# Edge layout without doubles, unchecked scatters for the first 156 columns, and the last waits on the sync engine

## The chip, the cores and the metric

One core of a Trainium2 chip. The metric is the device time of one execution in microseconds, the median of three runs.

## The reference, cut to what matters

```python
h = relu(layernorm(x))                                  # x: 100000 nodes x 64
z = concat([h[dst], h[src], edge_attr], axis=1)         # 25000 edges, sorted by dst
signal = softplus(batchnorm(z @ W_core.T + b_core))     # statistics over all 25000 edges
gate = sigmoid(batchnorm(z @ W_filter.T + b_filter))
out = x + h + segment_sum(gate * signal, dst)           # 100000 x 64
```

## The kernel before

The 25000 edges lie as 128 partitions of 196 columns (tiles of 128 edges); since 128 x 196 is 25088, the last partition starts 88 edges early and those doubles are masked. A turn is four tiles, and there are 49 turns. Pass one gathers both end rows of every edge by indirect DMA from GpSimd (392 gathers), multiplies them with the weights, takes the batch norm's statistics, and beside that computes x + h for all nodes. Pass two applies the batch norm, gate and softplus, sums runs of equal dst along each partition, and scatters the value of every run's last edge to `out` by indirect DMA (195 scatters); the rows of all other edges have an index out of bounds, which the bounds check drops. The last tile is combined across partitions and added by one more indirect DMA. The gathers run through a ring of four turns, and so do the scatters. Between the passes stands a seam: the statistics must be complete before the first value.

Of the kernel before, what the change touches and what calls it, by code (L numbers as in the profile page):

```python
# [98 lines left out]
def gnn_layer(nc, x, src, dst, edge_attr, w_filter, b_filter, g_filter, be_filter,  # L99
# [7 lines left out]
    DUP = P * EDGE_COLS - E  # L107
    SPLIT = TURNS - 5
    FIRST = (G - 1) * P
    HEAD = 2  # L110
    EARLY = E - 2 * G * P
# [7 lines left out]
    assert D == 64 and C == P and EDGE_COLS % G == 0 and TURNS % RING == 1 and DUP < EDGE_COLS  # L119
    assert 0 < REST <= P and DUP % G == 0 and DUP < SPLIT * G and EARLY % 2 == 0  # L120

    PA = (P - 1) // 16 * 16
# [3 lines left out]
    edge_rows = edge_attr[0:(P - 1) * EDGE_COLS, :].rearrange("(p t) d -> p t d", p=P - 1)  # L126
    edge_last = edge_attr[E - EDGE_COLS:E, :].rearrange("(p t) d -> p t d", p=1)

    ctx = ExitStack()
    with ctx:  # L130
# [23 lines left out]
        dst_once = sb("dst_once", [P, EDGE_COLS], I32)  # L154
        dst_next = sb("dst_next", [P, EDGE_COLS], I32)
# [31 lines left out]
        stats = sb("stats", [P, TURNS - 1, 6])  # L187
# [59 lines left out]
        pads_set = sem("pads_set")  # L247
        w_turned = sem("w_turned")
# [98 lines left out]
        CONST_LOADED = 16 * (6 + 6 + 6)  # L347
        IDX_LOADED = 16 * 3
        CONST_MADE = 11


        def load_index(eng, k, table, loaded):
            rows = table[0:(P - 1) * EDGE_COLS].rearrange("(p t) -> p t", p=P - 1)
            eng.dma_start(idx[0:PA, k, 0:EDGE_COLS], rows[0:PA, :]).then_inc(loaded, 16)
            eng.dma_start(idx[PA:P - 1, k, 0:EDGE_COLS], rows[PA:P - 1, :]).then_inc(loaded, 16)
            eng.dma_start(idx[P - 1:P, k, 0:EDGE_COLS],
                          table[E - EDGE_COLS:E].rearrange("(p t) -> p t", p=1)).then_inc(loaded, 16)

        @block.sync
        def _(sp):  # L360
            load_index(sp, 0, dst, idx_loaded)

            def loads(t):
                if t.within(NODE_TURNS):
                    rows = R_LAST if t.is_number(NODE_TURNS - 1) else R

                    wait_turn(sp, y_ready, t.back(RING), PIECES)
                    sp.dma_start(nodes[:, t.j, 0:rows, :], x_rows[:, bass.ds(t.at(R), rows), :]).then_inc(
                        nodes_loaded[t.j], 16)
# [15 lines left out]
            def store_kept(t):  # L385
                if not t.within(TURNS):
                    return
                wait_turn(sp, y_kept, t)
                sp.dma_start(y_keep[:, bass.ds(t.at(G * P), G * P)], keep_t[:, t.j % 2, :]).then_inc(
                    keep_stored[t.j], 16)  # L390

            def load_kept(t):
                wait_turn(sp, keep_turned, t.back(RING))
                sp.dma_start(kept[0:D, t.j, 0:G * P], y_keep[:, bass.ds(t.at(G * P), G * P)]).then_inc(
# [9 lines left out]
            def small_loads():  # L404
# [10 lines left out]
                rows = dst[0:(P - 1) * EDGE_COLS].rearrange("(p t) -> p t", p=P - 1)  # L415
                after = dst[1:(P - 1) * EDGE_COLS + 1].rearrange("(p t) -> p t", p=P - 1)
                for d, s in ((dst_once, rows), (dst_next, after)):
                    sp.dma_start(d[0:PA, :], s[0:PA, :]).then_inc(const_loaded, 16)
                    sp.dma_start(d[PA:P - 1, :], s[PA:P - 1, :]).then_inc(const_loaded, 16)
                sp.dma_start(dst_once[P - 1:P, DUP:EDGE_COLS],  # L420
                             dst[E - EDGE_COLS + DUP:E].rearrange("(p t) -> p t", p=1)).then_inc(const_loaded, 16)
                sp.dma_start(dst_next[P - 1:P, 0:EDGE_COLS - 1],
                             dst[E - EDGE_COLS + 1:E].rearrange("(p t) -> p t", p=1)).then_inc(const_loaded, 16)
# [21 lines left out]

        @block.gpsimd
        def _(pool):
            nc.gpsimd.memset(idx[:, :, EDGE_COLS:], 0).then_inc(pads_set, 1)
            nc.gpsimd.memset(dst_once[:], int(BIG)).then_inc(pads_set, 1)
            nc.gpsimd.memset(dst_next[:], int(BIG)).then_inc(pads_set, 1)  # L450
# [7 lines left out]
            pool.wait_ge(mean_cleared, 1)  # L458
# [3 lines left out]
            pool.wait_ge(const_made, 8)  # L462
# [7 lines left out]
            def gathers(t):  # L470
# [9 lines left out]
                for tile in range(G):  # L480
                    landed = end_gathered if t.is_number(TURNS - 1) and tile == G - 1 else gathered[t.j]
                    for side in range(2):
                        if t.is_number(0) and tile == 0 and side == 1:
                            pool.wait_ge(src_loaded, IDX_LOADED)
                        at = t.j * G + tile
                        index = idx[:, side, at:at + 1] if early else gather_idx[:, t.j, side, tile:tile + 1]
                        pool.indirect_dma_start(  # L487
                            out=ends[:, t.j, tile, side, :], out_offset=None, in_=x,
# [22 lines left out]
            def scatter(t):  # L511

                wait_turn(pool, sidx_staged, t)
# [18 lines left out]
            pool.wait_ge(runs_ready, 1)  # L532
            falls_seen = pool.value_load(unsorted[0:1, 0:1], min_val=0, max_val=E)  # L533
# [15 lines left out]
            pool.wait_ge(tail["added"], 16)  # L549
# [3 lines left out]
        def _(act):  # L553
# [5 lines left out]
            load_index(act, 1, src, src_loaded)  # L559
# [100 lines left out]
            first, end = slice(0, FIRST), slice(FIRST, G * P)  # L660
# [9 lines left out]
            nc.scalar.copy(ends_t[:, b, end], end_turned_ps[:, 0:P]).then_inc(end_copied, 1)  # L670
# [4 lines left out]
            nc.scalar.activation(ends_sq[:, end], end_centred_ps[:, 0:P], ACT.Square).then_inc(end_squared, 1)  # L675
# [3 lines left out]
            nc.scalar.activation(ends_ln[:, end], end_var_ps[:, 0:P], ACT.Ln, bias=eps[:], scale=1.0).then_inc(end_ln, 1)  # L679
# [7 lines left out]
            nc.scalar.activation(pre[:, last_pre + FIRST:last_pre + G * P], end_pre_ps[:, 0:P], ACT.Identity,  # L687
# [62 lines left out]
        def _(pe):  # L750
# [18 lines left out]
            def turn_edges(t):  # L769
# [3 lines left out]
                wait_slot(pe, edges_loaded, t, 3)  # L773
# [79 lines left out]
            first, end = slice(0, FIRST), slice(FIRST, G * P)  # L853
# [11 lines left out]
            for tile in range(G - 1):  # L865
# [11 lines left out]
            nc.tensor.transpose(end_turned_ps[:, 0:P], ends[:, last.j, G - 1].rearrange("p s d -> p (s d)"),  # L877
                                ident[:]).then_inc(end_turned, 1)
# [5 lines left out]
            nc.tensor.matmul(end_centred_ps[:, 0:P], centre_of[:], ends_t[:, b, end], start=True, stop=True).then_inc(  # L884
                end_centred, 1)
            wait_turn(pe, pre_copied, late)
            nc.tensor.matmul(end_pre_ps[:, 0:P], wt_edge[:, 1, :], edge_t[:, last.j, 1], start=True, stop=False)
            pe.wait_ge(end_squared, 1)
            nc.tensor.matmul(end_var_ps[:, 0:P], mean_of[:], ends_sq[:, end], start=True, stop=True).then_inc(end_var, 1)
# [4 lines left out]
            nc.tensor.matmul(end_pre_ps[:, 0:P], wt_nodes[:], ends_h[:, b, end], start=False, stop=True).then_inc(  # L894
# [12 lines left out]
            def turn_kept(t):  # L907
# [3 lines left out]
                for tile in range(G):  # L911
# [20 lines left out]
            with pe.If(pe.value_load(unsorted[0:1, 0:1], min_val=0, max_val=E)):  # L932
                with pe.Fori(0, EDGE_COLS - 1) as t:
                    combine(each, pe.snap(t + 1))
# [4 lines left out]
        def _(dve):  # L939
# [13 lines left out]

            dve.wait_ge(const_loaded, CONST_LOADED)
            dve.wait_ge(idx_loaded, IDX_LOADED)
            dve.wait_ge(const_made, CONST_MADE)
# [3 lines left out]
            linked(V.tensor_tensor(same[:], dst_next[:], dst_once[:], ALU.is_equal))  # L960
            linked(V.tensor_copy(dst_f[:], dst_once[:]))
            dve.wait_ge(falls_summed, 1)
            linked(V.tensor_scalar(is_sorted[:], k_ps[:, 0:1], 0.0, None, ALU.is_equal))
            linked(V.tensor_copy(unsorted[:], k_ps[:, 0:1]))
            linked(V.tensor_scalar(goes_on[:, 1:EDGE_COLS], same[:, 0:EDGE_COLS - 1], is_sorted[:], None, ALU.mult))

            linked(V.tensor_scalar(falls[:], same[:], -1.0, 1.0, ALU.mult, ALU.add))
            linked(V.tensor_scalar(same[:], falls[:], is_sorted[:], -BIG, ALU.mult, ALU.mult))
            V.scalar_tensor_tensor(run_idx[:], same[:], BIG, dst_f[:], ALU.add, ALU.add).then_inc(runs_ready, 1)
# [104 lines left out]
            def count_stats(t):  # L1074
# [5 lines left out]
                cols = pre[:, bass.ds(t.at(G * P), G * P)].rearrange("c (t p) -> c t p", t=G)  # L1080
                if not isinstance(t.i, int) or t.at(1) < SPLIT:
# [196 lines left out]
```

## Time and profile before

| what | value |
|---|---|
| median of 3 runs | 774.56 us (773.62 to 774.77) |
| profiled execution | 774.48 us, its span 772.8 us |
| GpSimd busy | 566.9 us (73%) |
| VectorE busy | 559.6 us (72%) |
| ScalarE busy | 388.0 us (50%) |
| TensorE busy (matmul) | 376.7 us (49%) |
| first and last start of a gather | 4.2 and 492.7 us |
| first and last start of a scatter to `out` (line 525) | 508.6 and 758.4 us |

The span is the stretch that the profile covers, from the first to the last record. Busy time counts only the instructions themselves; the time an engine stands between two of them is listed as idle, with what ended it. "issue" is idle time for which the profile shows no releaser.

### The profile page before, as it was taken

The page shows a single profiled execution, that of the slowest core. Times are in us where ns is not written, and L with a number is a line of the kernel's source. Part 1 is how long each engine was busy: PE and PEld are TensorE (multiplying, and loading weights), DVE is VectorE, ACT ScalarE, POOL GpSimd, SP SyncE. Part 2 cuts the span into 40 slices and gives each one's busy share as a digit, 9 for nine tenths or more (in the row PEclk, how much of TensorE's full clock was granted, in tenths as well). Part 3 has the DMA queues.
Part 4 walks back from the last instruction along what each step waited for, and adds up shares of the span by engine and source line. Part 5 has one row for each costly group of instructions (what it writes and reads, how often), then busy time and mean ns, then how long its engine had stood idle before and what let it go on. Part 6 is the DMA issues. An engine that isn't in the chain of part 4 may idle for free. (4 is left out here: it accounts for less than half of the span.)

```text
span 772.8 us, 8839 instructions
## 1 busy us (share of the span) xinstructions
PE 376.7 (49%) x1191; PEld 225.6 (29%) x1191; DVE 559.6 (72%) x1194; ACT 388.0 (50%) x885; POOL 566.9 (73%) x608
## 2 busy tenths in 40 slices
PE   0655555556665556555654566754333333333300
PEld 0333333333333333333332333433222222222200
DVE  0899989999998989999889898575554455445530
ACT  1455445555545444454445554587555655565510
POOL 7777777777777777777777777457777777777773
PEclk9988888888888867888789888955555555555555
DMA  5255555555554555555555543311111111111000
GB/s 149 73 176 163 171 168 170 168 170 167 167 170 149 156 163 166 158 166 164 161 169 169 168 139 111 93 51 60 43 50 50 50 43 50 50 49 43 30 23 11
DMA packets 49547, 89.66 MB, mean 116 GB/s; under 512 B 15169, under 2 KB 24111, under 8 KB 49536
## 3 DMA queue, kind: packets, MB, share of 16 engines
q1 hardware_dynamic: 30416, 70.91, 28.1%
q0 software_dynamic: 18960, 18.54, 9.6%
q10 hardware_dynamic: 160, 0.10, 0.0%
q14 instruction: 9, 0.07, 0.0%
q8 instruction: 2, 0.03, 0.0%
HBM read 51.82 MB, written 38.45 MB: 117 GB/s over the span
## 5 line engine op out<-in xcount | busy, mean ns | idle before, releaser
L487 POOL DMA_INDIRECT ends<-in_x,gather_idx x360 | 339.8, 944 | 109.7 <-issue 109.7
L525 POOL DMA_INDIRECT out<-edge,scatter_idx x195 | 191.7, 983 | 72.9 <-issue 46.0
L789 PE MATMUL turned_ps<-ident,ends 128*128 128x128 f32 x192 | 41.8, 358 | 183.8 <-DMA ends<-in_x,gather_idx 176.8
L630 ACT ACTIVATE node_ln<-node_var,eps 128x17 f32<-128x17 f32 x46 | 14.3, 310 | 161.3 <-DVE node_var L1011 161.3
L789 PEld LDWEIGHTS turned_ps<-ident,ends 128*128 128x128 f32 x192 | 27.3, 178 | 193.6 <-issue 150.9
L1045 DVE SCALAR_TENSOR_TENSOR row_ps<-node_y,row_ps 128x448 f32<-128x448 f32 x138 | 74.5, 540 | 12.2
L806 PE MATMUL var_ps<-ends_sq,mean_of 128*128 128x512 f32 x96 | 79.6, 927 | 2.7 <-ACT ends_sq L622 2.7
L1200 DVE COPY scatter_idx<-run_idx 128x4 int32 (+1 forms) x48 | 8.3, 172 | 94.7 <-DMA out<-edge,scatter_idx 94.7
L904 PE MATMUL turned_ps<-ident,ends_t 128*128 128x128 f32 x194 | 53.9, 434 | 46.9 <-ACT ends_t L706 41.9
L1054 DVE TENSOR_TENSOR node_y<-row_ps,nodes 128x448 f32<-128x448 f32 x138 | 73.5, 532 | 3.2
L811 PE MATMUL pre_ps<-edge_t,wt_edge 128*128 128x256 f32 x192 | 74.7, 531 | 0.8 <-ACT pre L607 0.8
L811 PEld LDWEIGHTS pre_ps<-edge_t,wt_edge 128*128 128x128 f32 x192 | 55.4, 289 | 49.3 <-issue 41.2
L1215 DVE SCALAR_TENSOR_TENSOR run<-run,goes_now,pre_ps 128x64 f32<-128x64 f32 x194 | 54.5, 281 | 15.0 <-DVE pre_ps L1204 9.5
L701 ACT COPY pre<-run 128x256 f32 (+1 forms) x49 | 19.7, 402 | 90.6 <-DVE run L1215 90.6
L1004 DVE SCALAR_TENSOR_TENSOR node_y<-row_ps,nodes 128x1088 f32<-128x1088 f32 x46 | 59.4, 1291 | 1.7
L1011 DVE TENSOR_REDUCE node_var<-node_sq 128x17 f32<-128x1088 f32 x46 | 58.9, 1281 | 1.3 <-ACT node_sq L615 1.2
L997 DVE TENSOR_REDUCE row_ps<-nodes 128x17 f32<-128x1088 f32 x46 | 59.1, 1285 | 0.0
L825 PE MATMUL pre_ps<-ends_h,wt_nodes 128*128 128x512 f32 x96 | 58.9, 700 | 0.0
L607 ACT ACTIVATE pre<-pre_ps,bias 128x512 f32 (+1 forms) x48 | 32.9, 686 | 49.9 <-PE pre_ps L825 49.7
L1063 DVE SCALAR_TENSOR_TENSOR ends_h<-centred_ps,ends_rstd 128x512 f32<-128x512 f32 x48 | 33.2, 691 | 28.3 <-ACT ends_rstd L599 27.8
L798 PE MATMUL centred_ps<-ends_t,centre_of 128*128 128x512 f32 x96 | 51.0, 614 | 3.1 <-ACT ends_t L587 2.9
L615 ACT ACTIVATE node_sq<-node_y 128x1088 f32<-128x1088 f32 x46 | 50.6, 1100 | 3.4 <-DVE node_y L1004 3.4
(172 smaller groups left out, 745.9 us busy)
## 6 DMA issues: line engine op xcount, KB each, us to landing
nodes<-in_x SPq DMA_DIRECT2D x45, 544.0 KB, 5.3
out<-node_y SPq DMA_DIRECT2D x45, 544.0 KB, 3.0
y_keep<-keep_t SPq DMA_DIRECT2D x49, 128.0 KB, 2.3
nodes<-y_keep SPq DMA_DIRECT2D x49, 128.0 KB, 2.6
ends<-in_x,gather_idx POOLq DMA_INDIRECT x360, 2.4
edge<-in_edge_attr SPq DMA_DIRECT2D x49, 112.0 KB
out<-edge,scatter_idx POOLq DMA_INDIRECT x195, 2.1
edge<-in_edge_attr SPq DMA_DIRECT2D x49, 15.0 KB
```

The source lines that it names most:

```text
L487: pool.indirect_dma_start(out=ends[:, t.j, tile, side, :], out_offset=None, in_=x, in_offset=bass.IndirectOffsetOnAxis(ap=index, axis=0),) ...
L525: pool.indirect_dma_start(out=out, out_offset=bass.IndirectOffsetOnAxis(ap=scatter_idx[:, t.j, tile:tile + 1], axis=0), in_=value[:, t.j, ...
L789: last = nc.tensor.transpose(turned_ps[b][:, tile * P:(tile + 1) * P], ends[:, t.j, tile].rearrange("p s d -> p (s d)"), ident[:])
L806: nc.tensor.matmul(var_ps[:], mean_of[:], ends_sq[:], start=True, stop=True).then_inc(var_done, 1)
L811: nc.tensor.matmul(parts[:, half, pairs], wt_edge[:, half, :], edge_t[:, t.j, pairs], start=half == 0, stop=False)
L825: nc.tensor.matmul(pre_ps[:], wt_nodes[:], ends_h[:, t.j % 2, :], start=False, stop=True).then_inc(multiplied, 1)
L997: V.reduce_sum(node_sum, nodes[:, t.j], axis=AX_X).then_inc(node_summed, 1)
L1004: V.scalar_tensor_tensor(node_y[:, t.j], per_row(node_sum), -1.0 / D, nodes[:, t.j], ALU.mult, ALU.add).then_inc(node_centred, 1)
L1011: V.reduce_sum(node_var[:, t.j % 2, :], node_sq[:], axis=AX_X).then_inc(node_var_ready, 1)
L1045: V.scalar_tensor_tensor(node_h[:, 0:n], node_y[:, t.j, rows], 0.0, node_rstd[:, rows].unsqueeze(2).to_broadcast([P, n, D]), ALU.max, ALU. ...
L1054: V.tensor_tensor(node_y[:, t.j, rows], node_h[:, 0:rows.stop - rows.start], nodes[:, t.j, rows], ALU.add).then_inc(y_ready, 1)
L1215: V.scalar_tensor_tensor(run[:, t.j, tile, :], before, goes_now[:, t.j, tile:tile + 1], msg[:, tile, :], ALU.mult, ALU.add).then_inc(run_s ...
```

## The change

The edges lie as 40 partitions of 196 and 88 of 195, so none is held twice; the last tile has 40 edges. Loads of indices and edges are split at partition 40 and issued from two queues; the index of the missing last column is set first and then overwritten for 40 partitions. In the first 39 turns (156 columns) an edge that isn't the last of its run gets the index of a later row of its partition, which is written again afterwards, in place of an index out of bounds, and these scatters carry no bounds check. A scatter turn first waits for the turn two before. GpSimd waits for the last turn's scatters only where dst isn't sorted, and the wait for the last transfers is the sync engine's. If dst isn't sorted, runs are multiplied by zero (`is_sorted`).

```diff
+    LONG = E - P * (EDGE_COLS - 1)      # 40
+    END = EDGE_COLS - 1                 # 195
+    FREE = (TURNS - 10) * G             # 156
+    STEP = 10
-    EARLY = E - 2 * G * P
+    EARLY = (TURNS - 2) * G * P
...
+        def load_long(eng, k, table, loaded):
+            eng.dma_start(idx[0:LONG, k, 0:END], long_rows(table)[:, 0:END]).then_inc(loaded, 16)
+        def load_short(eng, k, table, loaded):
+            eng.dma_start(idx[LONG:P, k, 0:END], short_rows(table)).then_inc(loaded, 16)
         @block.sync
-            load_index(sp, 0, dst, idx_loaded)
+            load_short(sp, 0, dst, idx_loaded)
...
-                    for d, s in ((edge[0:PA], edge_rows[0:PA]), (edge[PA:P - 1], edge_rows[PA:P - 1]),
-                                 (edge[P - 1:P], edge_last)):
-                        sp.dma_start(d[:, t.j, :, :], s[:, bass.ds(t.at(G), G), :]).then_inc(edges_loaded[t.j], 16)
+                    sp.dma_start(edge[0:LONG, t.j], edge_long[:, bass.ds(t.at(G), G), :]).then_inc(
+                        edges_loaded[t.j], 16)
+                    tiles = G - 1 if t.is_number(TURNS - 1) else G
+                    sp.dma_start(edge[LONG:P, t.j, 0:tiles, :],
+                                 edge_short[:, bass.ds(t.at(G), tiles), :]).then_inc(edges_loaded[t.j], 16)
...
+            last = Turn(sp, 0, TURNS - 1)
+            for n in range(1, RING):
+                wait_slot(sp, scattered, last.back(n), G)
+            sp.wait_ge(scattered[last.j], last.count(16 * G) - 16)
+            sp.wait_ge(tail["added"], 16)
...
         @block.gpsimd
             def scatter(t):
+                wait_slot(pool, scattered, t.back(2), G)
                 wait_turn(pool, sidx_staged, t)
...
-                    pool.indirect_dma_start(
-                        out=out, out_offset=bass.IndirectOffsetOnAxis(ap=scatter_idx[:, t.j, tile:tile + 1], axis=0),
-                        in_=value[:, t.j, tile, :], in_offset=None, bounds_check=last_row,
-                        oob_is_err=False).then_inc(scattered[t.j], 16)
-            run_turns(pool, scatter, TURNS, TURNS)
+                    index = bass.IndirectOffsetOnAxis(ap=scatter_idx[:, t.j, tile:tile + 1], axis=0)
+                    if isinstance(t.i, int) and not t.within(FREE // G):
+                        pool.indirect_dma_start(
+                            out=out, out_offset=index, in_=value[:, t.j, tile, :], in_offset=None,
+                            bounds_check=last_row, oob_is_err=False).then_inc(scattered[t.j], 16)
+                    else:
+                        pool.indirect_dma_start(
+                            out=out, out_offset=index, in_=value[:, t.j, tile, :],
+                            in_offset=None).then_inc(scattered[t.j], 16)
+            run_turns(pool, scatter, FREE // G, TURNS)
...
             for n in range(1, RING):
                 wait_slot(pool, scattered, end.back(n), G)
-            pool.wait_ge(scattered[end.j], end.count(16 * G) - 16)
             with pool.If(falls_seen):
+                pool.wait_ge(scattered[end.j], end.count(16 * G) - 16)
...
             add_rows(total[:], once_idx[:]).then_inc(tail["added"], 16)
-            pool.wait_ge(tail["added"], 16)
         @block.scalar
-            load_index(act, 1, src, src_loaded)
+            load_long(act, 0, dst, idx_loaded)
+            load_short(act, 1, src, src_loaded)
+            load_long(act, 1, src, src_loaded)
...
-            first, end = slice(0, FIRST), slice(FIRST, G * P)
+            first, end = slice(0, FIRST), slice(FIRST, FIRST + LONG)
...
         @block.vector
-            linked(V.tensor_tensor(falls[:], dst_next[:], idx[:, 0, 0:EDGE_COLS], ALU.is_lt))
-            V.reduce_sum(nfalls[:], falls[:], axis=AX_X).then_inc(falls_ready, 1)
+            V.tensor_tensor(falls[:, 0:END], row_after, row, ALU.is_lt)
+            linked(V.tensor_tensor(falls[:, END:EDGE_COLS], next_first[:], idx[:, 0, END:EDGE_COLS], ALU.is_lt))
+            V.tensor_tensor(long_run[:, 0:1], idx[:, 0, END - G:END - G + 1], idx[:, 0, END:EDGE_COLS], ALU.is_equal)
+            V.tensor_tensor(long_run[:, 1:2], idx[:, 0, 0:1], idx[:, 0, END - G:END - G + 1], ALU.is_equal)
+            linked(V.reduce_sum(nfalls[:], falls[:], axis=AX_X))
+            linked(V.tensor_tensor(nfalls[:], nfalls[:], long_run[:, 0:1], ALU.add))
+            V.tensor_tensor(nfalls[:], nfalls[:], long_run[:, 1:2], ALU.add).then_inc(falls_ready, 1)
...
+            for j in range(G):
+                far = 2 * G + j * STEP
+                V.tensor_tensor(target[:, j::G], idx[:, 0, far:far + FREE - G + 1:G], idx[:, 0, j:FREE:G], ALU.subtract)
...
+            linked(V.tensor_tensor(target[:], target[:], goes_on[:, 1:FREE + 1], ALU.mult))
+            V.tensor_tensor(run_idx[:, 0:FREE], target[:], idx[:, 0, 0:FREE], ALU.add)
...
-                cols = pre[:, bass.ds(t.at(G * P), G * P)].rearrange("c (t p) -> c t p", t=G)
-                if not isinstance(t.i, int) or t.at(1) < SPLIT:
-                    V.bn_stats(stats[:, bass.ds(t.at(1), 1), :], cols[:, :, 0:P - 1]).then_inc(counted, 1)
+                V.bn_stats(stats[:, bass.ds(t.at(1), 1), :], pre[:, bass.ds(t.at(G * P), G * P)]).then_inc(counted, 1)
...
-            last_cols = pre[:].rearrange("c (t p) -> c t p", p=P)[:, DUP:SPLIT * G, P - 1]
-            linked(V.bn_stats(stats[:, TURNS - 2, :], last_cols))
...
-                V.tensor_tensor(value[:, t.j, tiles], run[:, t.j, tiles],
-                                kept_ps[b][:, 0:G * D].rearrange("p (t d) -> p t d", t=G)[:, tiles],
-                                ALU.add).then_inc(value_ready, 1)
+                V.scalar_tensor_tensor(value[:, t.j, tiles], run[:, t.j, tiles], is_sorted[:],
+                                       kept_ps[b][:, 0:G * D].rearrange("p (t d) -> p t d", t=G)[:, tiles], ALU.mult,
+                                       ALU.add).then_inc(value_ready, 1)
```

## Rows read from the trace of the kernel before

**Rows 1.** Groups by line, GpSimd, 490 to 773 us: count | busy us, mean ns | idle.
```profile
L525 POOL DMA_INDIRECT out<-edge,scatter_idx x195 | 191.7, 983 | 72.9 <-issue 46.0 <-DVE edge L1186 13.8 <-DVE scatter_idx L1200 12.5
L487 POOL DMA_INDIRECT ends<-in_x,gather_idx x3 | 2.8, 943 | 0.9 <-issue 0.9
L507 POOL DMA_INDIRECT out<-total,once_idx x1 | 1.6, 1600 | 2.2 <-issue 2.2
L499 POOL DMA_INDIRECT out<-rest,rest_idx x1 | 0.9, 912 | 0.3 <-issue 0.3
```

**Rows 2.** Timeline, 600 to 606 us: start us, length us, engine, line, [idle before].
```profile
602.30 0.17 DVE L1200 COPY scatter_idx<-run_idx 128x4 int32 x1 [2.22 <-DMA out<-edge,scatter_idx]
```

**Rows 3.** Timeline, first gather, and ScalarE at the seam.
```profile
4.24 1.15 POOL L487 DMA_INDIRECT ends<-in_x,idx  x1 [0.94 <-DMA idx<-in_dst]
...
497.97 0.28 ACT L675 ACTIVATE ends_sq<-centred_ps 128x128 f32<-128x128 f32 x1
498.15 0.51 ACT L677 ACTIVATE ends_rstd<-ends_ln 128x384 f32<-128x384 f32 x1
```

More of the change, by code:

```diff
@@ L118, in gnn_layer, with long_rows, short_rows @@
     PIECES = -(-R // PIECE)
-    assert D == 64 and C == P and EDGE_COLS % G == 0 and TURNS % RING == 1 and DUP < EDGE_COLS
-    assert 0 < REST <= P and DUP % G == 0 and DUP < SPLIT * G and EARLY % 2 == 0
-    PA = (P - 1) // 16 * 16
+    assert D == 64 and C == P and EDGE_COLS % G == 0 and TURNS % RING == 1 and 0 < LONG < P and LONG % 2 == 0
+    assert 0 < REST <= P and FREE - G + 2 * G + (G - 1) * STEP < END - G
     x_rows = x[0:P * NODE_ROWS, :].rearrange("(p r) d -> p r d", p=P)
     out_rows = out[0:P * NODE_ROWS, :].rearrange("(p r) d -> p r d", p=P)
-    edge_rows = edge_attr[0:(P - 1) * EDGE_COLS, :].rearrange("(p t) d -> p t d", p=P - 1)
-    edge_last = edge_attr[E - EDGE_COLS:E, :].rearrange("(p t) d -> p t d", p=1)
+    def long_rows(table):
+        return table[0:LONG * EDGE_COLS].rearrange("(p t) -> p t", p=LONG)
+    def short_rows(table):
+        return table[LONG * EDGE_COLS:E].rearrange("(p t) -> p t", p=P - LONG)
+    edge_long = edge_attr[0:LONG * EDGE_COLS, :].rearrange("(p t) d -> p t d", p=LONG)
+    edge_short = edge_attr[LONG * EDGE_COLS:E, :].rearrange("(p t) d -> p t d", p=P - LONG)
     ctx = ExitStack()
@@ L153, in gnn_layer @@
         gather_idx = sb("gather_idx", [P, RING, 2, G], I32)
-        dst_once = sb("dst_once", [P, EDGE_COLS], I32)
-        dst_next = sb("dst_next", [P, EDGE_COLS], I32)
+        next_first = sb("next_first", [P, 1], I32)
+        real = sb("real", [P, 1])
+        long_run = sb("long_run", [P, 2])
+        target = sb("target", [P, FREE])
         same = sb("same", [P, EDGE_COLS])
@@ L186, in gnn_layer @@
         keep_t = sb("keep_t", [D, 2, G * P])
-        stats = sb("stats", [P, TURNS - 1, 6])
+        stats = sb("stats", [P, TURNS - 2, 6])
         last_stats = sb("last_stats", [P, 4, 6])
@@ L247, in gnn_layer @@
         pads_set = sem("pads_set")
+        ends_set = sem("ends_set")
         w_turned = sem("w_turned")
@@ L346, in gnn_layer @@
         LATE = TURNS - 2
[L347 to L357, printed above, removed]
+        CONST_LOADED = 16 * (6 + 6 + 2 + 2)
+        IDX_LOADED = 16 * 2
+        CONST_MADE = 12
+        def load_long(eng, k, table, loaded):
+            eng.dma_start(idx[0:LONG, k, 0:END], long_rows(table)[:, 0:END]).then_inc(loaded, 16)
+        def load_short(eng, k, table, loaded):
+            eng.dma_start(idx[LONG:P, k, 0:END], short_rows(table)).then_inc(loaded, 16)
         @block.sync
         def _(sp):
-            load_index(sp, 0, dst, idx_loaded)
+            load_short(sp, 0, dst, idx_loaded)
             def loads(t):
@@ L388, in store_kept @@
                 wait_turn(sp, y_kept, t)
-                sp.dma_start(y_keep[:, bass.ds(t.at(G * P), G * P)], keep_t[:, t.j % 2, :]).then_inc(
+                edges = FIRST if t.is_number(TURNS - 1) else G * P
+                sp.dma_start(y_keep[:, bass.ds(t.at(G * P), edges)], keep_t[:, t.j % 2, 0:edges]).then_inc(
                     keep_stored[t.j], 16)
@@ L393, in load_kept @@
                 wait_turn(sp, keep_turned, t.back(RING))
-                sp.dma_start(kept[0:D, t.j, 0:G * P], y_keep[:, bass.ds(t.at(G * P), G * P)]).then_inc(
+                edges = FIRST if t.is_number(TURNS - 1) else G * P
+                sp.dma_start(kept[0:D, t.j, 0:edges], y_keep[:, bass.ds(t.at(G * P), edges)]).then_inc(
                     keep_loaded[t.j], 16)
@@ L414, in small_loads @@
                 sp.wait_ge(pads_set, 3)
[L415 to L423, printed above, removed]
+                sp.dma_start(next_first[0:LONG, :],
+                             dst[EDGE_COLS:(LONG + 1) * EDGE_COLS].rearrange("(p t) -> p t", p=LONG)[:, 0:1],
+                             allow_slow_non_contiguous=True).then_inc(const_loaded, 16)
+                sp.dma_start(next_first[LONG:P - 1, :], short_rows(dst)[1:P - LONG, 0:1],
+                             allow_slow_non_contiguous=True).then_inc(const_loaded, 16)
+                sp.wait_ge(ends_set, 1)
+                for k, table in enumerate((dst, src)):
+                    sp.dma_start(idx[0:LONG, k, END:EDGE_COLS], long_rows(table)[:, END:EDGE_COLS],
+                                 allow_slow_non_contiguous=True).then_inc(const_loaded, 16)
             run_turns(sp, turn, LOOPED, TURNS + RING - 2)
@@ L448, in _ @@
             nc.gpsimd.memset(idx[:, :, EDGE_COLS:], 0).then_inc(pads_set, 1)
-            nc.gpsimd.memset(dst_once[:], int(BIG)).then_inc(pads_set, 1)
-            nc.gpsimd.memset(dst_next[:], int(BIG)).then_inc(pads_set, 1)
+            nc.gpsimd.memset(next_first[:], int(BIG)).then_inc(pads_set, 1)
+            nc.gpsimd.memset(pre[:, (TURNS - 1) * G * P + FIRST + LONG:], 0.0).then_inc(pads_set, 1)
+            nc.gpsimd.memset(real[:], 0.0).then_inc(mean_cleared, 1)
             nc.gpsimd.memset(ident[:], 0.0).then_inc(const_made, 1)
@@ L457, in _ @@
             nc.gpsimd.memset(mean_of[:], 0.0).then_inc(mean_cleared, 1)
-            pool.wait_ge(mean_cleared, 1)
+            pool.wait_ge(mean_cleared, 2)
+            nc.gpsimd.memset(real[0:LONG, :], 1.0).then_inc(const_made, 1)
             for half in range(2):
@@ L485, in gathers @@
                         at = t.j * G + tile
-                        index = idx[:, side, at:at + 1] if early else gather_idx[:, t.j, side, tile:tile + 1]
+                        rows = LONG if landed is end_gathered else P
+                        index = idx[:, side, at:at + 1] if early else gather_idx[0:rows, t.j, side, tile:tile + 1]
                         pool.indirect_dma_start(
-                            out=ends[:, t.j, tile, side, :], out_offset=None, in_=x,
+                            out=ends[0:rows, t.j, tile, side, :], out_offset=None, in_=x,
                             in_offset=bass.IndirectOffsetOnAxis(ap=index, axis=0),
@@ L669, in _ @@
             act.wait_ge(end_turned, 1)
-            nc.scalar.copy(ends_t[:, b, end], end_turned_ps[:, 0:P]).then_inc(end_copied, 1)
+            nc.scalar.copy(ends_t[:, b, end], end_turned_ps[:, 0:LONG]).then_inc(end_copied, 1)
             wait_turn(act, h_ready, last.back(2))
@@ L674, in _ @@
             act.wait_ge(end_centred, 1)
-            nc.scalar.activation(ends_sq[:, end], end_centred_ps[:, 0:P], ACT.Square).then_inc(end_squared, 1)
+            nc.scalar.activation(ends_sq[:, end], end_centred_ps[:, 0:LONG], ACT.Square).then_inc(end_squared, 1)
             wait_turn(act, ln_ready, last)
@@ L678, in _ @@
             act.wait_ge(end_var, 1)
-            nc.scalar.activation(ends_ln[:, end], end_var_ps[:, 0:P], ACT.Ln, bias=eps[:], scale=1.0).then_inc(end_ln, 1)
+            nc.scalar.activation(ends_ln[:, end], end_var_ps[:, 0:LONG], ACT.Ln, bias=eps[:], scale=1.0).then_inc(end_ln, 1)
             act.wait_ge(end_ln, 1)
@@ L772, in turn_edges @@
                 wait_turn(pe, edge_copied, t.back(1))
-                wait_slot(pe, edges_loaded, t, 3)
+                wait_slot(pe, edges_loaded, t, 2)
                 pe.sem_inc(pe_waited, 1)
@@ L849, in _ @@
             centre(late)
-            first, end = slice(0, FIRST), slice(FIRST, G * P)
+            first, end = slice(0, FIRST), slice(FIRST, FIRST + LONG)
             b = last.j % 2
@@ L876, in _ @@
             pe.wait_ge(end_gathered, 2 * 16)
-            nc.tensor.transpose(end_turned_ps[:, 0:P], ends[:, last.j, G - 1].rearrange("p s d -> p (s d)"),
-                                ident[:]).then_inc(end_turned, 1)
+            nc.tensor.transpose(end_turned_ps[:, 0:LONG], ends[0:LONG, last.j, G - 1].rearrange("p s d -> p (s d)"),
+                                ident[0:LONG, 0:LONG]).then_inc(end_turned, 1)
             wait_turn(pe, ln_ready, late)
@@ L883, in _ @@
             pe.wait_ge(end_copied, 1)
-            nc.tensor.matmul(end_centred_ps[:, 0:P], centre_of[:], ends_t[:, b, end], start=True, stop=True).then_inc(
+            nc.tensor.matmul(end_centred_ps[:, 0:LONG], centre_of[:], ends_t[:, b, end], start=True, stop=True).then_inc(
                 end_centred, 1)
             wait_turn(pe, pre_copied, late)
-            nc.tensor.matmul(end_pre_ps[:, 0:P], wt_edge[:, 1, :], edge_t[:, last.j, 1], start=True, stop=False)
+            nc.tensor.matmul(end_pre_ps[:, 0:LONG], wt_edge[:, 1, :], edge_t[:, last.j, 1, 0:LONG], start=True,
+                             stop=False)
             pe.wait_ge(end_squared, 1)
-            nc.tensor.matmul(end_var_ps[:, 0:P], mean_of[:], ends_sq[:, end], start=True, stop=True).then_inc(end_var, 1)
+            nc.tensor.matmul(end_var_ps[:, 0:LONG], mean_of[:], ends_sq[:, end], start=True, stop=True).then_inc(end_var, 1)
             wait_turn(pe, h_ready, last)
@@ L893, in _ @@
             pe.wait_ge(end_h, 1)
-            nc.tensor.matmul(end_pre_ps[:, 0:P], wt_nodes[:], ends_h[:, b, end], start=False, stop=True).then_inc(
+            nc.tensor.matmul(end_pre_ps[:, 0:LONG], wt_nodes[:], ends_h[:, b, end], start=False, stop=True).then_inc(
                 end_multiplied, 1)
@@ L910, in turn_kept @@
                 pe.sem_inc(pe_waited, 1)
-                for tile in range(G):
+                for tile in range(G - 1 if t.is_number(TURNS - 1) else G):
                     last = nc.tensor.transpose(kept_ps[t.j % 2][:, tile * D:(tile + 1) * D],
@@ L959, in _ @@
-            V.reduce_sum(nfalls[:], falls[:], axis=AX_X).then_inc(falls_ready, 1)
-            linked(V.tensor_tensor(same[:], dst_next[:], dst_once[:], ALU.is_equal))
-            linked(V.tensor_copy(dst_f[:], dst_once[:]))
+            dve.wait_ge(const_loaded, CONST_LOADED)
+            row, row_after = idx[:, 0, 0:END], idx[:, 0, 1:EDGE_COLS]
+            V.tensor_tensor(falls[:, 0:END], row_after, row, ALU.is_lt)
+            linked(V.tensor_tensor(falls[:, END:EDGE_COLS], next_first[:], idx[:, 0, END:EDGE_COLS], ALU.is_lt))
@@ new lines, in _ @@
+            V.tensor_tensor(long_run[:, 0:1], idx[:, 0, END - G:END - G + 1], idx[:, 0, END:EDGE_COLS], ALU.is_equal)
[3 more added lines that the diff above has]
+            V.tensor_tensor(nfalls[:], nfalls[:], long_run[:, 1:2], ALU.add).then_inc(falls_ready, 1)
+            V.memset(same[:, END:EDGE_COLS], 0.0)
@@ L962, in _ @@
+            V.tensor_tensor(same[:, 0:END], row_after, row, ALU.is_equal)
+            V.tensor_copy(dst_f[:], idx[:, 0, 0:EDGE_COLS])
+            for j in range(G):
+                far = 2 * G + j * STEP
+                V.tensor_tensor(target[:, j::G], idx[:, 0, far:far + FREE - G + 1:G], idx[:, 0, j:FREE:G], ALU.subtract)
             dve.wait_ge(falls_summed, 1)
-            linked(V.tensor_scalar(is_sorted[:], k_ps[:, 0:1], 0.0, None, ALU.is_equal))
+            V.tensor_scalar(is_sorted[:], k_ps[:, 0:1], 0.0, None, ALU.is_equal)
@@ L964, in _ @@
             linked(V.tensor_copy(unsorted[:], k_ps[:, 0:1]))
[L965 to L969, printed above, removed]
+            linked(V.tensor_scalar(goes_on[:, 1:EDGE_COLS], same[:, 0:END], is_sorted[:], None, ALU.mult))
@@ new lines, in _ @@
+            linked(V.tensor_tensor(target[:], target[:], goes_on[:, 1:FREE + 1], ALU.mult))
+            V.tensor_tensor(run_idx[:, 0:FREE], target[:], idx[:, 0, 0:FREE], ALU.add)
+            late = slice(FREE, EDGE_COLS)
+            linked(V.tensor_scalar(falls[:, late], same[:, late], -1.0, 1.0, ALU.mult, ALU.add))
+            linked(V.tensor_scalar(same[:, late], falls[:, late], is_sorted[:], -BIG, ALU.mult, ALU.mult))
+            V.scalar_tensor_tensor(run_idx[:, late], same[:, late], BIG, dst_f[:, late], ALU.add, ALU.add).then_inc(
+                runs_ready, 1)
@@ L1126, in _ @@
             V.bn_stats(last_stats[:, 3, :], pre[:, late.at(G * P):late.at(G * P) + G * P]).then_inc(counted, 1)
-            first, end = slice(0, FIRST), slice(FIRST, G * P)
+            first, end = slice(0, FIRST), slice(FIRST, FIRST + LONG)
             b = last.j % 2
@@ L1135, in _ @@
             dve.wait_ge(end_rstd, 1)
-            V.scalar_tensor_tensor(ends_h[:, b, end], end_centred_ps[:, 0:P], 0.0, ends_rstd[:, b, end], ALU.max,
+            V.scalar_tensor_tensor(ends_h[:, b, end], end_centred_ps[:, 0:LONG], 0.0, ends_rstd[:, b, end], ALU.max,
                                    ALU.mult).then_inc(end_h, 1)
@@ L1139, in _ @@
             wait_turn(dve, h_ready, last)
-            V.tensor_tensor(keep_t[:, b, first], turned_ps[b][0:D, first], ends_h[0:D, b, first], ALU.add)
-            dve.wait_ge(end_h, 1)
-            V.tensor_tensor(keep_t[:, b, end], end_turned_ps[0:D, 0:P], ends_h[0:D, b, end], ALU.add).then_inc(y_kept, 1)
+            V.tensor_tensor(keep_t[:, b, first], turned_ps[b][0:D, first], ends_h[0:D, b, first], ALU.add).then_inc(
+                y_kept, 1)
             wait_turn(dve, pre_copied, last)
@@ L1185, in _ @@
             dve.wait_ge(run_step, HEAD)
-            V.tensor_tensor(value[:, 0, head], run[:, 0, head, :],
-                            kept_ps[0][:, 0:HEAD * D].rearrange("p (t d) -> p t d", t=HEAD), ALU.add).then_inc(
-                head_value, 1)
+            V.scalar_tensor_tensor(value[:, 0, head], run[:, 0, head, :], is_sorted[:],
+                                   kept_ps[0][:, 0:HEAD * D].rearrange("p (t d) -> p t d", t=HEAD), ALU.mult,
+                                   ALU.add).then_inc(head_value, 1)
             def messages(t):
@@ L1203, in messages @@
                 wait_turn(dve, signal_ready, t)
+                if t.is_number(TURNS - 1):
+                    V.scalar_tensor_tensor(msg[:, G - 1], signal[:, G - 1], real[:], gate[:, b, G - 1], ALU.mult, ALU.mult)
+                    tiles = slice(0, G - 1)
                 V.tensor_tensor(msg[:, tiles], signal[:, tiles], gate[:, b, tiles], ALU.mult).then_inc(msg_ready, 1)
```

20 lines of the change are left out of this document (8 added, 12 removed).

## The prediction

> GpSimd's issuing of indirect DMAs bounds both passes. In pass two, 195 scatters start from 508.6 to 758.4 us, each 983 ns busy plus about 0.30 us idle "issue", a step of 1.28 us [rows 1]. VectorE sits idle 2.22 us per turn waiting for a scatter to land [rows 2], so it and ScalarE have room.
>
> The terms:
> 1. Unchecked scatters. A gather without a check takes 943 ns over 128 rows, a checked scatter 983 ns [rows 1]. I take the 40 ns as the price of the check; over 156 scatters that is 6.2 us. That the difference belongs to the check and not to the direction isn't shown by these rows; the checked 32-row scatter at 912 ns shows only that rows cost little. The rows now redirected instead of dropped go to DMA engines that are a tenth busy.
> 2. End. Between the last scatter and the add, GpSimd idles 2.2 us, mostly on the landing of the scatters. Without that wait, a value load, a branch and 0.3 us of issue remain: 1.6 us gained. Moving the final wait to the sync engine I count as nothing.
> 3. Start. The first gather waits 0.94 us on the third index load [rows 3]; two loads on two queues land earlier: 0.6 us.
> 4. Seam. ScalarE's rstd of the first 384 columns stands behind the square of the end tile [rows 3]; 40 columns instead of 128 give 0.4 us in all.
>
> Pass one keeps 392 gathers at the same step. VectorE's longer index preparation delays the consumers by about 1 us, which the ring of four turns (40 us of gathers) hides; dropping doubles from the statistics saves nothing on the path.
>
> Sum: 6.2 + 1.6 + 0.6 + 0.4 = 8.8 us, so 774.6 - 8.8 = 765.8 us.
>
> The strongest way to the other side: the new wait at the head of each scatter turn breaks the gap of 0.30 us; another 0.30 us in each of 49 turns is 14.7 us and ends at 780 us. If the check is free, the time is 772 us, still faster.
>
> I predict 765.8 us, range 762.5 to 770.5; faster by over 0.2% 0.93, within 0.2% 0.04, slower 0.03.

## The result and the profile after

| | median | profiled span |
|---|---|---|
| before | 774.56 us (5 runs, 773.62 to 775.45) | 772.8 us |
| after | 770.88 us (5 runs, 770.38 to 771.09) | 769.1 us |

The ratio is 0.9952, 95% interval 0.9938 to 0.9967: 3.7 us less, where 8.8 us less was forecast.

The groups of GpSimd in the trace after, by line and with shapes apart (count | busy us, mean ns | idle before, and what ended it), stand beside [rows 1]:

```profile
L512 POOL DMA_INDIRECT ends<-in_x,gather_idx x360 | 339.6, 943 | 109.7 <-issue 109.7
L558 POOL DMA_INDIRECT out<-edge,scatter_idx x156 | 151.2, 969 | 62.4 <-issue 35.4 <-DVE edge L1231 15.2 <-DVE scatter_idx L1245 11.6
L554 POOL DMA_INDIRECT out<-edge,scatter_idx x39 | 38.3, 983 | 11.9 <-issue 9.7 <-DVE scatter_idx L1245 2.1
L532 POOL DMA_INDIRECT out<-total,once_idx x1 | 1.6, 1607 | 0.3 <-issue 0.3
```

The scatters stand apart now: 156 without a check at 969 ns (line 558) and 39 with one at 983 ns (line 554). The add has 0.3 us of idle ahead of it instead of 2.2.

The timeline of GpSimd after, at the start, at the seam and at the end, stands beside the first line of [rows 3]; columns are start us, length us, engine, line, and in brackets the idle time before it and what ended it:

```profile
3.44 1.16 POOL L512 DMA_INDIRECT ends<-in_x,idx  x1 [0.35 <-DMA idx<-in_dst]
6.41 1.02 POOL L512 DMA_INDIRECT ends<-in_x,idx  x1 [1.81 <-DMA idx<-in_src]
...
493.39 0.92 POOL L512 DMA_INDIRECT ends<-in_x,gather_idx  x1 [0.30 <-issue]
...
510.72 1.01 POOL L558 DMA_INDIRECT out<-edge,scatter_idx  x1 [15.18 <-DVE edge L1231]
...
758.40 0.98 POOL L554 DMA_INDIRECT out<-edge,scatter_idx  x1 [0.30 <-issue]
759.69 1.61 POOL L532 DMA_INDIRECT out<-total,once_idx  x1 [0.30 <-issue]
```

The same places in the trace before, for the starts that are subtracted below:

```profile
5.70 0.96 POOL L487 DMA_INDIRECT ends<-in_x,idx  x1 [0.31 <-issue]
...
492.66 0.94 POOL L487 DMA_INDIRECT ends<-in_x,gather_idx  x1 [0.30 <-issue]
...
508.61 1.02 POOL L525 DMA_INDIRECT out<-edge,scatter_idx  x1 [13.79 <-DVE edge L1186]
...
758.42 0.98 POOL L525 DMA_INDIRECT out<-edge,scatter_idx  x1 [0.30 <-issue]
761.63 1.60 POOL L507 DMA_INDIRECT out<-total,once_idx  x1 [2.23 <-issue]
```

How the wait ahead of the add was made up before, from the chain of work that ended last (start us, length us, what); the DMA's time counts from the start of its scatter to its landing:

```profile
746.18 0.19 POOLq L533
...
758.42 2.16 DMA out<-edge,scatter_idx
...
760.89 0.74 issue
761.63 1.60 POOL out L507
```

The last scatter ends on GpSimd at 759.40 us and lands at 760.58, so 1.18 of the 2.23 us idle are the landing; the other 1.05 us are the branch and issue behind it. The value load (line 533) had run at 746.18 us, beside the scatters.

GpSimd issues its indirect DMAs at an even step, so six stretches between its starts and ends split the whole span:

| stretch | before | after | difference |
|---|---|---|---|
| span's start to the last gather's start | 492.66 | 493.39 | +0.73 |
| last gather to first scatter (the seam) | 15.95 | 17.33 | +1.38 |
| first to last scatter | 249.81 | 247.68 | -2.13 |
| last scatter to the add's start | 3.21 | 1.29 | -1.92 |
| add's start to its end | 1.60 | 1.61 | +0.01 |
| add's end to the span's end | 9.57 | 7.80 | -1.77 |
| sum | 772.8 | 769.1 | -3.70 |

What the checks bring (2.13 us), start and seam lose again in this pair of traces (0.73 + 1.38 us); what is left is the size of the end (1.92 + 1.77 us).

### The profile page after: what moved, and what is told of

The parts are those of the page before. It is cut to its first block and busy times, and to the rows that moved or that the text cites. A ratio compares the mean times of both kernels' runs of the same rounds, so it can differ in the third digit from the quotient of the medians.

```text
span 769.1 us, 8715 instructions
## 1 busy us (share of the span) xinstructions
PE 376.0 (49%) x1190; PEld 224.9 (29%) x1190; DVE 563.7 (73%) x1206; ACT 387.7 (50%) x885; POOL 564.5 (73%) x610
## 5 line engine op out<-in xcount | busy, mean ns | idle before, releaser
L558 POOL DMA_INDIRECT out<-edge,scatter_idx x156 | 151.2, 969 | 62.4 <-issue 35.4
L840 PE MATMUL var_ps<-ends_sq,mean_of 128*128 128x512 f32 x96 | 77.0, 898 | 1.0 <-ACT ends_sq L656 1.0
L859 PE MATMUL pre_ps<-ends_h,wt_nodes 128*128 128x512 f32 x96 | 60.6, 719 | 0.0
L1052 DVE TENSOR_REDUCE row_ps<-nodes 128x17 f32<-128x1088 f32 x46 | 59.1, 1285 | 0.0
```

The lines of the kernel that those rows point to most:

```text
L558: pool.indirect_dma_start(out=out, out_offset=index, in_=value[:, t.j, tile, :], in_offset=None).then_inc(scattered[t.j], 16)
L840: nc.tensor.matmul(var_ps[:], mean_of[:], ends_sq[:], start=True, stop=True).then_inc(var_done, 1)
L859: nc.tensor.matmul(pre_ps[:], wt_nodes[:], ends_h[:, t.j % 2, :], start=False, stop=True).then_inc(multiplied, 1)
L1052: V.reduce_sum(node_sum, nodes[:, t.j], axis=AX_X).then_inc(node_summed, 1)
```

## The experiments

In each, the times of the kernel before on the same chip are the base of the ratio. The first four ran on one chip, where the kernel after was not run unchanged, so a small difference from the kernel after is read from the traces and not from the medians.

### All scatters checked again

```diff
-                    if isinstance(t.i, int) and not t.within(FREE // G):
+                    if True:
                         pool.indirect_dma_start(... bounds_check=last_row, oob_is_err=False)
```

> The kernel after, with the bounds check put back on the 156 scatters that lost it; their indices stay in bounds, so the check drops nothing. Theory: the check costs 14 ns per scatter and nothing else of pass two changed. Expected: 983 ns mean for all 195, first to last scatter 249.8 us instead of 247.7, time 773.1 us (+2.2). Rival 1: the 14 ns came from the indices (no row is dropped any more), not from the check: 969 ns stay, time 770.9 us. Rival 2, from the prediction: the check costs 40 ns and something else new in the turn (the wait for the turn two before) eats 26 ns of it: then the scatters go to over 1000 ns, time about 777 us.

Measured: 772.81 us, before 775.23 us, ratio 0.9974 (0.9963 to 0.9985). Its group of scatters, and the first and the last of them:

```profile
L554 POOL DMA_INDIRECT out<-edge,scatter_idx x195 | 191.6, 983 | 73.6 <-issue 45.1 <-DVE edge L1231 14.5 <-DVE scatter_idx L1245 13.7
...
510.02 1.02 POOL L554 DMA_INDIRECT out<-edge,scatter_idx  x1 [14.52 <-DVE edge L1231]
...
759.73 0.98 POOL L554 DMA_INDIRECT out<-edge,scatter_idx  x1 [0.30 <-issue]
```

The scatters run from 510.02 to 759.73 us, 249.71 us. So the 14 ns are the check's and not the dropped rows': 983 ns with indices that are all in bounds, as with the ones that the check drops. The idle per scatter is the same 0.30 us with the new wait in the turn as without it (62.4 - 15.2 = 47.2 us over 155 in the kernel after, 72.9 - 13.8 = 59.1 us over 194 before), so that wait eats nothing. The median is near the 773.1 us expected, but the runs lie between 772.1 and 775.1 us, wider than the effect: the trace carries this verdict, not the total.

### All gathers checked

```diff
+            last_row = pool.snap(pool.to_reg(N - 1))
             def gathers(t):
...
                         pool.indirect_dma_start(
                             out=ends[0:rows, t.j, tile, side, :], out_offset=None, in_=x,
                             in_offset=bass.IndirectOffsetOnAxis(ap=index, axis=0),
+                            bounds_check=last_row, oob_is_err=False,
                         ).then_inc(landed, 16)
```

> The kernel after, with a bounds check that drops nothing added to all 392 gathers. The prediction took the whole difference of 40 ns between a gather and a checked scatter as the check's. Theory: the check costs 14 ns in either direction and the other 26 ns belong to the direction: gathers 957 ns, pass one 5.5 us longer, time 776.4 us. Rival: the check costs 40 ns in a gather: 983 ns, pass one 15.7 us longer, time 786.6 us. If pass one were not bound by the gathers' issue, the time would stay below either.

Measured: 790.16 us, ratio 1.0196 (1.0179 to 1.0212). The gathers, the last one, and the first scatter:

```profile
L514 POOL DMA_INDIRECT ends<-in_x,gather_idx x360 | 358.6, 996 | 109.7 <-issue 109.7
...
513.80 0.98 POOL L514 DMA_INDIRECT ends<-in_x,gather_idx  x1 [0.31 <-issue]
...
529.25 1.02 POOL L560 DMA_INDIRECT out<-edge,scatter_idx  x1 [13.24 <-DVE edge L1233]
```

Neither number held: a checked gather takes 996 ns, 53 ns more than an unchecked one, and the last gather starts 20.4 us later (513.80 against 493.39), which is 52 ns for each of the 391 ahead of it. The span grew by 18.4 us only, since this trace's seam took 529.25 - 513.80 = 15.45 us instead of 17.33. Two things follow. Pass one is bound by the gathers' issue, since nearly all of it comes through (53 ns on each of 391 would be 20.7 us). And the price of a check is not one number: 53 ns on a gather, 14 ns on a scatter. Unchecked, a scatter takes 26 ns more than a gather (969 and 943); checked, 13 ns less (983 and 996). What on GpSimd makes that difference was not tested.

### The final waits on GpSimd again

```diff
         @block.sync
-            for n in range(1, RING):
-                wait_slot(sp, scattered, last.back(n), G)
-            sp.wait_ge(scattered[last.j], last.count(16 * G) - 16)
-            sp.wait_ge(tail["added"], 16)
         @block.gpsimd
             add_rows(total[:], once_idx[:]).then_inc(tail["added"], 16)
+            pool.wait_ge(scattered[end.j], end.count(16 * G) - 16)
+            pool.wait_ge(tail["added"], 16)
```

> The kernel after, with the final waits (the last turn's scatters and the add) moved from the sync engine to GpSimd, behind the issue of the add. Theory: after the add's end the span went on for 9.6 us with the wait on GpSimd and 7.8 us with it on the sync engine, so the mover is who waits: expected 9.6 us again from the add's end to the span's end, time 772.7 us (+1.8). Rival: the tail became shorter because the add's own transfer or the block's end changed for another reason: 7.8 us stay, time 770.9 us.

Measured: 771.74 us, ratio 0.9951 (0.9938 to 0.9964). Seam and end of its timeline:

```profile
core 0 of [0], span 769.6 us
...
493.67 0.92 POOL L507 DMA_INDIRECT ends<-in_x,gather_idx  x1 [0.30 <-issue]
...
509.50 1.01 POOL L553 DMA_INDIRECT out<-edge,scatter_idx  x1 [13.68 <-DVE edge L1228]
...
757.03 0.98 POOL L549 DMA_INDIRECT out<-edge,scatter_idx  x1 [0.30 <-issue]
758.32 1.61 POOL L527 DMA_INDIRECT out<-total,once_idx  x1 [0.30 <-issue]
```

From the add's end (758.32 + 1.61 = 759.93) to the span's end are 9.7 us, as before the change (9.57) and not 7.80. In all three the add lands 3.1 or 3.2 us after its issue, so the transfer is the same and the length of the close depends on which engine stands in the wait. The expected +1.8 us did not show in the total: the ratio is the kernel after's own (0.9951 and 0.9952, each within 0.0015). In the profiled execution the shorter seam, 509.50 - 493.67 = 15.83 us instead of 17.33, makes up for it; for the other four executions that isn't shown. The stretch alone carries the verdict. It is the same in every trace: 7.78 to 7.87 us in the six with the sync engine in the last wait, 9.57 and 9.67 us in the two with GpSimd.

### The src index ahead of the node load

```diff
         @block.sync
             load_short(sp, 0, dst, idx_loaded)
+            load_short(sp, 1, src, src_loaded)
         @block.scalar
             load_long(act, 0, dst, idx_loaded)
-            load_short(act, 1, src, src_loaded)
             load_long(act, 1, src, src_loaded)
```

> The kernel after, with the load of the src index of the 88 short partitions issued by the sync engine right behind its dst load, ahead of its first node load, instead of by ScalarE. In the kernel after the second gather waited 1.8 us for the src index, which was issued behind the first 544 KB node load and landed 4 us later. Theory: the src index shares the DMA engines with that node load; put ahead of it, it lands by about 4.7 us, the second gather starts at 4.9 instead of 6.4 us, every later gather is 1.5 us earlier and the time is 769.4 us (-1.5). Rival: the start does not carry through to the end, since VectorE and not the gathers' issue sets pass one: the last gather starts at 493.4 us as in the kernel after, time 770.9 us. What TensorE's clock does at the seam is read beside it.

Measured: 769.26 us, ratio 0.9917 (0.9902 to 0.9931), the lowest of all. First in the kernel after, then in this one, the engine that waits for both src loads, and GpSimd:

```profile
1.32 0.36 SPq L378 DMA_DIRECT2D nodes<-in_x  x1
...
1.79 0.36 ACTq L364 DMA_DIRECT2D idx<-in_src  x1
...
6.25 0.17 DVE L992 COPY idx<-idx 128x2 int32<-128x2 int32 x1 [6.25 <-DMA idx<-in_src]
```

```profile
1.48 0.29 ACTq L364 DMA_DIRECT2D idx<-in_src  x1
1.66 0.36 SPq L379 DMA_DIRECT2D nodes<-in_x  x1
...
3.67 0.17 DVE L992 COPY idx<-idx 128x2 int32<-128x2 int32 x1 [3.67 <-DMA idx<-in_src]
4.94 0.95 POOL L513 DMA_INDIRECT ends<-in_x,idx  x1 [0.31 <-issue]
...
492.39 0.92 POOL L513 DMA_INDIRECT ends<-in_x,gather_idx  x1 [0.31 <-issue]
...
510.24 1.01 POOL L559 DMA_INDIRECT out<-edge,scatter_idx  x1 [15.70 <-DVE edge L1231]
```

The last src load is issued 0.31 us earlier and lands 2.6 us earlier. Two things changed for it: the 544 KB node load is no longer in front, and the other src load no longer shares its queue. No run separates them; but before the change all three src loads stood on one queue, the last issued at 2.01 us and ahead of the first node load (2.08 us), and the second gather did not wait for them. That speaks for the node load. The second gather starts at 4.94 instead of 6.41 us and waits for nothing. The last gather starts 1.0 us earlier; the other 0.5 us of the 1.47 went into gathers of 945 instead of 943 ns in this execution. So the start does carry through. The median, 2.5 us below that of the kernel with the waits on GpSimd on the same chip, goes the same way; the profiled execution was the slowest of the five, with a seam of 510.24 - 492.39 = 17.85 us.

### The kernel before with the end alone, and the kernel after beside it

The first takes only this part of the change into the kernel before:

```diff
         @block.sync
+            for n in range(1, RING):
+                wait_slot(sp, scattered, last.back(n), G)
+            sp.wait_ge(scattered[last.j], last.count(16 * G) - 16)
+            sp.wait_ge(tail["added"], 16)
         @block.gpsimd
-            pool.wait_ge(scattered[end.j], end.count(16 * G) - 16)
             with pool.If(falls_seen):
+                pool.wait_ge(scattered[end.j], end.count(16 * G) - 16)
...
-            pool.wait_ge(tail["added"], 16)
```

> The kernel before with the change's end alone: the wait for the last turn's scatters only where dst is unsorted, and the final waits on the sync engine; layout, index loads, checks and statistics as before. Theory: the end gives 1.9 us ahead of the add (idle 2.2 to 0.3 us) and 1.8 us behind it (9.6 to 7.8 us from the add's end to the span's end), 3.7 us in all, so this kernel takes 3.7 us less than the kernel before (ratio 0.9952), as much as the whole change. Rival, the prediction: the end is worth 1.6 us (ratio 0.998), since the place of the final wait is worth nothing, and the scatters without a check bring the rest.

The second is the kernel after, unchanged.

> The kernel after, unchanged, beside the kernel with the end alone. Theory: layout and checks together give as much back as they bring (2.2 us from the check; lost 0.7 us at the second gather, and at the seam anything from nothing to 2 us by TensorE's clock in that execution), so this one is within 1.5 us of the end alone. If TensorE's clock at the seam varies from execution to execution, this trace may show the three large matmuls of the last turn at full clock (0.9 us a pair), and then a seam of 15.8 us between the starts of the last gather and the first scatter instead of 17.3; if it is fixed by the kernel, 17.3 us again. Rival, the prediction: 5 us faster than the end alone.

Measured: before 774.23 us, the end alone 770.00 us, ratio 0.9949 (0.9935 to 0.9962); the kernel after 769.42 us, ratio 0.9939 (0.9926 to 0.9953). The end alone, then the kernel after in this run, at the second gather, seam and end:

```profile
core 0 of [0], span 767.9 us
...
5.26 0.96 POOL L493 DMA_INDIRECT ends<-in_x,idx  x1 [0.30 <-issue]
...
492.19 0.94 POOL L493 DMA_INDIRECT ends<-in_x,gather_idx  x1 [0.30 <-issue]
...
507.34 1.02 POOL L531 DMA_INDIRECT out<-edge,scatter_idx  x1 [12.99 <-DVE edge L1190]
...
757.16 0.98 POOL L531 DMA_INDIRECT out<-edge,scatter_idx  x1 [0.30 <-issue]
758.44 1.60 POOL L513 DMA_INDIRECT out<-total,once_idx  x1 [0.30 <-issue]
```

```profile
core 0 of [0], span 767.2 us
...
6.35 1.02 POOL L512 DMA_INDIRECT ends<-in_x,idx  x1 [1.75 <-DMA idx<-in_src]
...
493.38 0.91 POOL L512 DMA_INDIRECT ends<-in_x,gather_idx  x1 [0.30 <-issue]
...
508.89 1.01 POOL L558 DMA_INDIRECT out<-edge,scatter_idx  x1 [13.36 <-DVE edge L1231]
...
756.45 0.98 POOL L554 DMA_INDIRECT out<-edge,scatter_idx  x1 [0.30 <-issue]
757.74 1.61 POOL L532 DMA_INDIRECT out<-total,once_idx  x1 [0.31 <-issue]
```

With the end alone, 1.28 us lie between the last scatter and the add, and 7.86 us from the add's end (760.04) to the span's end, against 3.21 and 9.57 before: 1.93 + 1.71 = 3.6 us from the end, where the kernel after has 3.7. The rest of the gain is start and seam, which this kernel leaves unchanged and which vary by themselves: in its profile the last gather starts at 492.19 us and the seam takes 15.15 us, against 492.66 and 15.95 before. The whole change is 0.6 us below the end alone, with intervals that overlap. The two traces show what cancels: in the whole change the scatters take 2.3 us less (247.56 against 249.82), the last gather starts 1.2 us later and the seam takes 0.4 us more.

The seam of this second trace of the kernel after is 508.89 - 493.38 = 15.51 us, not 17.33. The large matmuls of the last turn show why. First the trace after, then this one: two stretches of 2 us (busy us and count of PE, PEld, DVE, ACT and POOL, then the granted clock, 1.00 being full, the DMA share and GB/s), and the matmuls of 512 and of 384 columns there (busy us of the pair, mean ns of one):

```profile
494.00:496.00 2.00, 1.28 (x3) 0.84 (x3) 0.39 (x3) 0.48 (x1) 1.24 (x2) 0.62 0.33 66
496.00:498.00 2.00, 2.00 (x4) 0.36 (x2) 0.00 (x0) 0.49 (x1) 0.00 (x0) 0.53 0.04 9
...
L859 PE MATMUL pre_ps<-ends_h,wt_nodes 128*128 128x512 f32 x2 | 1.9, 1050 | 0.0
L905 PE MATMUL centred_ps<-ends_t,centre_of 128*128 128x384 f32 x2 | 1.6, 914 | 0.7 <-ACT ends_t L698 0.7
```

```profile
494.00:496.00 2.00, 1.28 (x6) 0.69 (x5) 1.01 (x4) 0.53 (x2) 1.22 (x2) 1.00 0.04 5
496.00:498.00 2.00, 2.00 (x9) 0.80 (x7) 0.53 (x1) 1.37 (x4) 0.00 (x0) 1.00 0.30 70
...
L859 PE MATMUL pre_ps<-ends_h,wt_nodes 128*128 128x512 f32 x2 | 1.0, 592 | 0.0
...
L905 PE MATMUL centred_ps<-ends_t,centre_of 128*128 128x384 f32 x2 | 0.9, 524 | 0.7 <-ACT ends_t L698 0.7
```

The same kernel has its granted clock near the lower level (1.2 GHz) from 494 to 498 us in one execution and at full level (2.4 GHz) in the other. The pair of line 905 takes 0.7 us less there, the pair of line 859 0.9 us less and that of line 926 0.5 us less, one behind the other: about the 1.8 us between the seams. So the lower clock isn't fixed by the kernel. Whether the execution or the chip makes the difference isn't shown.

## Why the prediction was wrong

The kernel became 3.7 us faster (770.88 against 774.56 us) where 8.8 us were forecast, with a range that ended at 762.5 and 770.5 us. The direction was right, but not by the terms given: the check and the end were mis-sized, the start had the wrong sign, the seam's gain didn't show, and 1.8 of the 3.7 us came from a step that the sum had at nothing. The main cause of the measured gain is the end of the kernel and not the unchecked scatters. The kernel before with nothing but the new end took 770.0 us against 774.23 us, ratio 0.9949, and the whole change on the same chip 769.42 us, ratio 0.9939. The 2.1 us that the unchecked scatters did bring were used up at the start and the seam.

**The check, forecast 6.2 us, measured 2.1 us: the step that failed.** The prediction subtracted an unchecked gather (943 ns) from a checked scatter (983 ns) and took the 40 ns as the price of the check, for 156 scatters. It said itself that the direction might hold part of it, but kept the whole in the sum, and its other case set the check free altogether. The scatters without a check took 969 ns, and the first to last scatter 247.68 instead of 249.81 us. With the check put back on them, indices still all in bounds, they took 983 ns and 249.71 us from first to last. So the check costs a scatter 14 ns, dropped rows or not. With a check added to the gathers these went from 943 to 996 ns and the kernel to 790.16 us: there it costs 53 ns. A difference between two operations of different direction was no measure of the check in either.

**The end, forecast 1.6 us, measured 3.7 us.** That GpSimd no longer waits ahead of the add for the last scatters to land was foreseen, and gave 1.92 us. The prediction called the idle time mostly landing and left a value load and a branch in it. The value load had run 12 us before the last scatter, so it was never in that time; the last scatter landed 2.16 us after its start, which is 1.18 us of the 2.23 us idle; and without the wait the rest went too, down to the 0.30 us between any two indirect DMAs. The Trainium skill, "DMA: Bandwidth & Descriptors", section "Anatomy of one DMA — SWDGE (gpsimd) path", puts most of a small transfer's fixed 2 us down to waiting for the receipt of the write; the trace's landing time agrees in size, and how it splits no run here shows. The larger miss, and the second step that failed, is "moving the final wait to the sync engine I count as nothing". From the add's end to the span's end it was 9.57 us before and 7.80 us after; with the final waits put back on GpSimd it was 9.7 us again, with the add landing 3.1 or 3.2 us after its issue in all three. The total of that last kernel did not show it, 771.74 us and ratio 0.9951 as for the whole change; in its trace a seam shorter by 1.5 us makes up for it. What GpSimd does there after its wait has no record in the trace, so why its close is 1.8 us longer stays open; that it is, all eight traces show: 9.57 and 9.67 us in the two with GpSimd in the last wait, 7.78 to 7.87 us in the six with the sync engine in it, among them the kernel before with the new end alone (7.86 us).

**The start, forecast 0.6 us gained, measured 0.7 us lost.** The prediction looked at the first gather only, which did start 0.8 us earlier (3.44 instead of 4.24 us). But the second gather needs the src index. Taking loads off the sync engine let its 544 KB node load be issued at 1.32 us, ahead of the last src index load at 1.79 us, and the src index landed only by 6.25 us. The second gather waited 1.81 us and started at 6.41 instead of 5.70 us. Every gather follows at a fixed step, so the last one too was late by 0.73 us; against the trace of the old layout with the new end it was late by 1.2 us. With the src load of the short partitions issued ahead of the node load, the index was there by 3.67 us, the second gather started at 4.94 us, and the kernel took 769.26 us, ratio 0.9917 to the kernel before. That load then also stood on another queue than the other src load, so the share of the node load isn't measured by itself.

**The seam, forecast 0.4 us gained, measured 1.4 us lost in the profiled execution.** The smaller last tile does shorten its operations (ScalarE's square from 0.28 to 0.20 us), but the seam varies by more than that from trace to trace. In the trace after, the granted clock of TensorE fell to 0.62 and 0.53 between 494 and 498 us, and the pair of matmuls over 384 columns took 1.6 instead of 0.9 us; in a second trace of the same kernel the clock stayed at 1.00 there and the seam was 15.51 us instead of 17.33. Where the src index was loaded ahead of the nodes the clock fell too, and the seam took 17.85 us. In the traces at full clock it was 15.95 us before the change and 15.15 us with the new end alone; in the new layout it was 15.45 us with all gathers checked, 15.51 us in the second trace of the whole change, 15.83 us with the final waits put back on GpSimd and 16.67 us with all scatters checked. So no gain of the smaller tile is shown, and at least 1.8 us of a seam can come and go with the kernel unchanged. What else moves it wasn't tested. Nor was whether the new layout makes the lower clock more likely: two of its six traces had it, neither of the two in the old layout. The Trainium skill, "TensorE: Matmul & The Clock Gate", Part 1 on the clock gate, section "What's actually happening", says of the warm-up at a kernel's start that the same kernel runs a different number of matmuls at the lower clock from run to run. These two traces show such a difference too, in the middle of a kernel.

The rest held. The new wait in each scatter turn, for the scatters of two turns before, opened no gap: the idle time stayed at 0.30 us per scatter, so the 14.7 us forecast for the worse case never came. Pass one was bound by the gathers' issue: 53 ns more on each of the 391 gathers ahead of it moved the last gather by 20.4 us. VectorE's longer index preparation cost nothing that shows: of the 0.73 us by which the last gather was late, 0.71 stood already at the second.

The sum of the four misses, from the two profiled executions: 4.1 us too much from the check, 1.3 at the start and 1.8 at the seam, less 2.1 too little at the end, makes the 5.1 us between 8.8 and 3.7.

## What to carry to other kernels

Price an option of an operation against the same operation in the same direction; a neighbour of another kind shows only that there is a difference. Where one engine issues at an even step, add up the whole span by the starts of its instructions, the stretch after the last one too: the engine that stands in the last wait can be worth nearly as much as a change to every step in between (here 1.8 and 2.1 us). Before fewer loads are counted as a gain, see which big transfer now gets ahead of a small one that an early instruction waits for.

## What the runs showed of the hardware

- A bounds check on an indirect DMA of 128 rows costs GpSimd 14 ns on a scatter (969 to 983) and 53 ns on a gather (943 to 996).
- Whether rows are in fact dropped makes no difference to it: 983 ns either way.
- From the end of the last DMA's issue to the end of the span it takes 9.6 to 9.7 us when GpSimd stands in the last wait (two traces) and 7.8 to 7.9 us when the sync engine does (six traces).
- The same kernel had TensorE's granted clock at 0.53 in one execution and 1.00 in another, from 496 to 498 us; the seams of the two differed by 1.8 us.
